# Router and down projection of four row tiles from split half floats, and a buffer handed over block by block

## What was changed

For tiles 3 to 6 the float32 row is no longer turned on TensorE. ScalarE rounds the row, scaled by its root mean square, to half floats; GpSimd scales the row once more into a float32 buffer and subtracts the half floats from it, which gives a second, low half float. Both go through a DMA transpose, and both lie in the space of ctx pieces that have been read. w is split in the same way, scaled by its size, which costs squares of w, two roots, and one pass of ScalarE and one of VectorE. TensorE multiplies high with high, high with low and low with high, all in half floats (24 instructions of 136 columns per tile); `pick` takes the scales out again. Tiles 0, 1, 2 and 7 stay as they were.

A piece of the second ctx block is now written into q2 as soon as the last tile of the first block has read that piece, and tiles 4 and 5 are multiplied piece by piece, side by side. The fill at the start has 22 multiplications in place of 27. The orders of all engines and of the loads are rewritten; of these only the later part of TensorE's is shown.

```diff
-    WARM = 27
+
+    SPLIT = (3, 4, 5, 6)
+    WHOLE = tuple(t for t in range(T) if t not in SPLIT)
+    LOW_ON_POOL = (3, 4, 5, 6)
+
+    REST = 2
+
+    TOP = 2.0 ** 15
+    WARM = 22
     PRE = 5
     assert ER == P and N == 2 * H and D == N and T == 8 and K == 8 and B == 2 and E == 8
...
-        SUM0, SUM1, NMEAN2, SQSUM, VAR2, INV2, COEF = range(7)
+        SUM0, SUM1, NMEAN2, SQSUM, VAR2, INV2, COEF, MS2, ROOT2, SCALE2, GAIN2 = range(11)
+
+
+        def x2_split(t):
+            return ctx_f[:, SPLIT.index(t), :].bitcast(F16)
+
+        def x2_split_T(t):
+            return ctx_f[:, len(SPLIT) + SPLIT.index(t), :].bitcast(F16).rearrange("p (k m) -> p k m", m=P)
...
+            def transpose_high(t):
+                sp.wait_ge(high_ready, SPLIT.index(t) + 1)
+                sp.dma_start_transpose(x2_split_T(t)[:, 0:K, :], x2_split(t)[:, 0:D]).then_inc(high_landed[t], 16)
+
+            def transpose_low(t):
+                sp.wait_ge(low_ready[t], 1)
+                sp.dma_start_transpose(x2_split_T(t)[:, K:2 * K, :], x2_split(t)[:, D:2 * D]).then_inc(low_landed[t], 16)
...
                 if b:
 
-                    pool.wait_ge(main_done, 2 * HEAD)
+                    if k == 0:
+                        pool.wait_ge(main_done, 2 * HEAD - 2)
+                    if k < K - 1:
+                        pool.wait_ge(block_free, max(1, k - REST + 1))
+                    else:
+                        pool.wait_ge(main_done, 2 * HEAD)
                 ts(low_bytes(q2[:, k, :]), ctx_f[:, n, :], r_s2, g_z2, ALU.mult, ALU.add).then_inc(q2_ready, 1)
...
+            def scale_x2(t):
+
+                pool.wait_ge(scale2_ready, SPLIT.index(t) + 1)
+                if t == LOW_ON_POOL[0]:
+                    pool.wait_ge(b_lo_ready, 1)
+                else:
+                    pool.wait_ge(low_ready[LOW_ON_POOL[LOW_ON_POOL.index(t) - 1]], 1)
+                link(ts(bT[:, :], x_all[:, t, :], ln2[:, SCALE2, t:t + 1], None, ALU.mult))
+
+            def low_part_of_x2(t):
+                pool.wait_ge(high_ready, SPLIT.index(t) + 1)
+                tt(x2_split(t)[:, D:2 * D], bT[:, :], x2_split(t)[:, 0:D], ALU.subtract).then_inc(low_ready[t], 1)
...
+            def square_w():
+
+                act.wait_ge(w_landed, 16)
+                nc.scalar.activation(unread3[:, :].rearrange("p (k e) -> p k e", e=E), wT[:, :, 0:E], ACT.Square,
+                                     accum_out=w_rows[:, W:W + 1])
+                nc.scalar.activation(unread2[:, :].rearrange("p (k e) -> p k e", e=ER), wT[:, :, E:W], ACT.Square,
+                                     accum_out=w_rows[:, W + 1:W + 2]).then_inc(w_squared, 1)
+
+            def high_part_of_w():
+                act.wait_ge(w_ready, 1)
+                act.wait_ge(w_scaled, 1)
+                nc.scalar.activation(w_split[:, 0, :, 0:E], wT[:, :, 0:E], ACT.Identity, scale=w_scale[:, 0:1])
+                nc.scalar.activation(w_split[:, 0, :, E:W], wT[:, :, E:W], ACT.Identity, scale=w_scale[:, 1:2]).then_inc(w_high_ready, 1)
+
+            def root2(t):
+                act.wait_ge(ms2_ready, SPLIT.index(t) + 1)
+                nc.scalar.activation(ln2[:, ROOT2, t:t + 1], ln2[:, MS2, t:t + 1], ACT.Sqrt, scale=N / TOP ** 2).then_inc(root2_ready, 1)
+
+            def high_part_of_x2(t):
+                act.wait_ge(scale2_ready, SPLIT.index(t) + 1)
+                if t == SPLIT[0]:
+
+                    act.wait_ge(q2_ready, K)
+                nc.scalar.activation(x2_split(t)[:, 0:D], x_all[:, t, :], ACT.Identity,
+                                     scale=ln2[:, SCALE2, t:t + 1]).then_inc(high_ready, 1)
...
+            def mean_square2(t):
+                dve.wait_ge(sq_ready, t + 1)
+                link(ts(col(VAR2, t), col(SQSUM, t), 1.0 / N, EPS, ALU.mult, ALU.add))
+                ts(col(MS2, t), col(NMEAN2, t), col(NMEAN2, t), col(VAR2, t), ALU.mult, ALU.add).then_inc(ms2_ready, 1)
+
+            def scale2(t):
+
+                mark(nc.vector.reciprocal(col(INV2, t), col(VAR2, t)))
+                dve.wait_ge(root2_ready, SPLIT.index(t) + 1)
+                nc.vector.reciprocal(col(SCALE2, t), col(ROOT2, t)).then_inc(scale2_ready, 1)
+
+            def gain2(t):
+                seen()
+                mark(ts(col(GAIN2, t), col(ROOT2, t), col(ROOT2, t), col(INV2, t), ALU.mult, ALU.mult))
+
+            def scales_of_w():
+                dve.wait_ge(w_root_ready, 1)
+                link(ts(w_size[:, :], w_root[:, :], 1e-18, None, ALU.max))
+                mark(ts(unscale[:, :], w_size[:, 0:1], w_size[:, 1:2], None, ALU.mult))
+                nc.vector.reciprocal(w_scale[:, :], w_size[:, :]).then_inc(w_scaled, 1)
+
+            def low_part_of_w():
+                dve.wait_ge(w_high_ready, 1)
+                stt(out=w_split[:, 1, :, 0:E], in0=wT[:, :, 0:E], scalar=w_scale[:, 0:1], in1=w_split[:, 0, :, 0:E],
+                    op0=ALU.mult, op1=ALU.subtract)
+                stt(out=w_split[:, 1, :, E:W], in0=wT[:, :, E:W], scalar=w_scale[:, 1:2], in1=w_split[:, 0, :, E:W],
+                    op0=ALU.mult, op1=ALU.subtract).then_inc(w_low_ready, 1)
...
             def block_product(t, k):
 
-                pe.wait_ge(q2_ready, k + 1)
-                if k == 0:
-                    pe.wait_ge(a1T_low, t + 1)
-                    if t == HEAD - 1:
-
+                first = 0 if t < HEAD else K
+                pe.wait_ge(q2_ready, first + k + 1)
+                if t < HEAD:
+                    if k == 0:
+                        pe.wait_ge(a1T_low, t + 1)
+                        if t == HEAD - 1:
+
+                            pe.wait_ge(a1T_high, t + 1)
+                    if k == K // 2:
                         pe.wait_ge(a1T_high, t + 1)
-                if k == K // 2:
-                    pe.wait_ge(a1T_high, t + 1)
-                if k == K - 1:
+                elif k == 0:
+                    pe.wait_ge(a1T_landed[t], 16)
+                    if t == HEAD:
+
+                        pe.wait_ge(joined, 6)
+                        pe.wait_ge(x2T_ready, 2 * len([u for u in WHOLE if u < 3]))
+                    else:
+                        pe.wait_ge(res_ready, 2)
+                if t == HEAD - 1 and k == REST:
+
+                    pe.wait_ge(rest_ready, 1)
+                    pe.wait_ge(q2_ready, K)
+                    add_rest(t, (0, 1))
+                elif t != HEAD - 1 and k == K - 1:
                     pe.wait_ge(rest_ready, 1)
                     add_rest(t, (0, 1))
                 for h in range(2):
                     last = product(t, h, k)
                     if k == K - 1:
                         last.then_inc(main_done, 1)
+                if t == HEAD - 1 and REST <= k < K - 1:
+                    last.then_inc(block_free, 1)
...
+
+            def logits_high(t):
+
+                pe.wait_ge(w_high_ready, 1)
+                pe.wait_ge(w_low_ready, 1)
+                logits_bank(t)
+                pe.wait_ge(high_landed[t], 16)
+                for k in range(K):
+                    for part in range(2):
+                        nc.tensor.matmul(banks[LOGIT[t]][:, 0:W], x2_split_T(t)[:, k, :], w_split[:, part, k, :],
+                                         start=(k == 0 and part == 0), stop=False)
+
+            def logits_low(t):
+
+                pe.wait_ge(low_landed[t], 16)
+                for k in range(K):
+                    last = nc.tensor.matmul(banks[LOGIT[t]][:, 0:W], x2_split_T(t)[:, K + k, :], w_split[:, 0, k, :],
+                                            start=False, stop=(k == K - 1))
+                last.then_inc(logits_done, 1)
...
+            logits(0, 1)
             block_product(3, 5)
-            logits(0, 0)
+            logits(1, 0)
             block_product(3, 6)
-            logits(0, 1)
             transpose_x2(2, 0)
             block_product(3, 7)
-            logits(1, 0)
             transpose_wh(0)
+            logits(1, 1)
             transpose_x2(2, 1)
-            logits(1, 1)
+            logits(2, 0)
             lora(0, 0)
-            transpose_x2(3, 0)
-            logits(2, 0)
+            block_product(4, 0)
             transpose_wh(1)
+            block_product(4, 1)
+            lora(0, 1)
+            block_product(4, 2)
             logits(2, 1)
-            lora(0, 1)
-            logits(3, 0)
-            transpose_x2(3, 1)
+            block_product(4, 3)
+            block_product(5, 0)
+            block_product(4, 4)
+            block_product(5, 1)
+            block_product(4, 5)
+            block_product(5, 2)
+            block_product(4, 6)
+            block_product(5, 3)
+            block_product(4, 7)
+            block_product(5, 4)
             lora(1, 0)
+            block_product(5, 5)
+            block_product(5, 6)
             transpose_wh(2)
+            block_product(5, 7)
+            half_product(6, 0, 0)
+            half_product(6, 0, 1)
+            half_product(6, 1, 0)
             lora(1, 1)
```

(268 more changed lines are left out.)

105 lines of the change are left out of this document (58 added, 47 removed).

## The program it belongs to

```python
def fake_quant(x, s, z):
    q = clip(round(x / s + z), 0, 255)
    return (q - z) * s

# x: (2, 512, 1024), ctx: (2, 1024, 1024), float32
x = x + fake_quant(layernorm(x), s1, z1) @ fake_quant(ctx, s2, z2)   # batched over 2
x2 = layernorm(x)
logits = x2 @ route_w.T                      # (.., 8 experts)
i = argmax(logits)                           # top 1
h = einsum("bsd,erd->bser", x2, A)           # 8 experts x rank 16
wh = (one_hot(i) * max(logits))[..., None] * h
out = x + einsum("bser,eor->bso", wh, Bw)
```

## Baseline

| | |
|---|---|
| time, median of 3 runs | 81.81 us (81.79 to 82.93) |
| profiled execution, its own time | 81.9 us |
| span of that execution | 80.1 us |
| TensorE (PE) busy | 75.0 us, 94% of the span |
| VectorE (DVE) busy | 58.2 us, 73% |
| ScalarE (ACT) busy | 49.7 us, 62% |
| GpSimd (POOL) busy | 39.1 us, 49% |
| granted TensorE clock | 9 tenths or more in all 40 slices |

### Its profile

One profiled execution on the slowest core, in us unless ns is written; L12 is line 12 of the kernel. 1 busy time (PEld: TensorE's weight loads), 2 busy tenths in 40 slices (PEclk: granted clock), 3 DMA queues, 4 the chain that ended last, 5 costly groups with the idle time before them and its releaser, 6 DMA issues.

```text
span 80.1 us, 1461 instructions
## 1 busy us (share of the span) xinstructions
PE 75.0 (94%) x445; PEld 50.5 (63%) x445; DVE 58.2 (73%) x200; ACT 49.7 (62%) x85; POOL 39.1 (49%) x70
## 2 busy tenths in 40 slices
PE   4999999999999999999999999999999999997920
PEld 1333555454466789999975566676677787995700
DVE  4488896878199995999898768536826744969870
ACT  4994767999769869999097078869607121911000
POOL 6972299958995989999998400521000000000000
PEclk9999999999999999999999999999999999999999
DMA  0799999999999999999314784600600600024595
GB/s 0 201 350 409 417 419 415 407 411 409 414 401 409 407 411 411 405 411 197 79 63 199 159 332 172 122 9 0 122 9 0 262 12 0 0 98 164 211 376 200
DMA packets 9704, 19.01 MB, mean 237 GB/s; under 512 B 4960, under 2 KB 4960, under 8 KB 9696
## 3 DMA queue, kind: packets, MB, share of 16 engines
q1 hardware_dynamic: 9552, 18.91, 65.4%
q10 hardware_dynamic: 144, 0.00, 0.1%
HBM read 13.67 MB, written 4.19 MB: 223 GB/s over the span
## 4 chain that ended last, share of the span: by engine, by line
PE 89%; DVE 6%; issue 1%; DVEq 0%
PE bank L711 35%; PE bank L775 19%; PE bank L801 13%; PE bank L762 9%; DVE x_all L577 4%; PE bank L794 4%; PE bank L796 3%; PE bank L795 3%; PE bank L697 2%; PE bank L781 1%; DVE warm L580 0%; DVE top_at L560 0%; DVE one_hot L563 0%; PE bank L753 0%; DVE top L559 0%
## 5 line engine op out<-in xcount | busy, mean ns | idle before, releaser
L711 PE MATMUL bank<-q,a1T 128*128 128x512 f16 x128 | 32.6, 379 | 0.0
L240 POOL TENSOR_SCALAR q<-ctx_f,fixed,given 128x1024 uint8<-128x1024 f32 x16 | 19.0, 1197 | 4.4 <-DMA ctx_f<-in_ctx_dram 4.1
L543 DVE SCALAR_TENSOR_TENSOR x_all<-bank,fixed,x_all 128x512 f32<-128x512 f32 x16 | 11.8, 746 | 9.2 <-PE bank L711 9.2
L711 PEld LDWEIGHTS bank<-q,a1T 128*128 128x128 f16 x128 | 11.9, 98 | 10.0 <-issue 1.6
L775 PEld LDWEIGHTS bank<-wT,x2T 128*128 128x128 f32 x128 | 16.6, 190 | 2.0 <-ACT x2T L377 0.5
L775 PE MATMUL bank<-wT,x2T 128*128 128x136 f32 x128 | 17.5, 280 | 0.0
L377 ACT COPY x2T<-bank 128x512 f32<-128x512 f32 x16 | 9.2, 578 | 6.4 <-PE bank L762 6.3
L577 DVE SCALAR_TENSOR_TENSOR x_all<-bank,offset,x_all 128x512 f32<-128x512 f32 x16 | 11.5, 748 | 1.7 <-PE bank L796 1.7
L801 PE MATMUL bank<-warm 128*128 128x512 f16 x35 | 10.7, 471 | 1.2 <-DVE warm L580 1.2
L383 ACT ACTIVATE unread<-x_all,ln 128x1024 bf16<-128x1024 f32 x8 | 9.2, 1148 | 3.2 <-DVE ln L548 3.2
L498 DVE BATCH_NORM_STATS2 stats<-x_all 128x6 f32<-128x512 f32 x16 | 10.5, 683 | 0.4 <-DMA x_all<-in_x_dram 0.3
(11 more groups left out here) (86 smaller groups left out, 87.5 us busy)
## 6 DMA issues: line engine op xcount, KB each, us to landing
ctx_f<-in_ctx_dram SPq DMA_DIRECT2D x16, 512.0 KB, 14.1
x_all<-in_x_dram SPq DMA_DIRECT2D x7, 512.0 KB, 14.2
out_dram<-x_all SPq DMA_DIRECT2D x6, 512.0 KB, 2.6
out_dram<-x_all SPq DMA_DIRECT2D x4, 256.0 KB, 2.1
wT<-in_down_dram SPq DMA_DIRECT2D x1, 544.0 KB, 13.4
x_all<-in_x_dram SPq DMA_DIRECT2D x2, 256.0 KB, 3.7
bT<-in_up_dram SPq DMA_DIRECT2D x1, 512.0 KB, 17.8
a1T<-a SPq DMA_TRANSPOSE x4, 3.1
```

Of the source, the lines that this page charges most:

```text
L240: ts(low_bytes(q2[:, k, :]), ctx_f[:, n, :], r_s2, g_z2, ALU.mult, ALU.add).then_inc(q2_ready, 1)
L543: stt(out=x_half(t, h), in0=banks[MAIN[t][h]][:, :], scalar=s12, in1=x_half(t, h), op0=ALU.mult, op1=ALU.add, accum_out=col(SUM0 + h, t)). ...
L711: return nc.tensor.matmul(banks[MAIN[t][h]][:, :], a1T[:, t, k, :], q2[:, k, H * h:H * h + H], start=(k == 0), stop=(k == K - 1))
```

## Expected

TensorE was taken to bound the kernel until past 66 us, VectorE's additions and the store from 72.80. Removing 11.0 us and adding 5.5 gains 5.5, perhaps half a microsecond from the fill, less 0.9: 77.2 us, range 74.8 to 80.3.

## On the chip

Change in run time: +2.4%.

The changed kernel takes 85.31 us, the median of four executions (83.95 to 86.08); beside it the kernel before took 82.03 us, median of four. The ratio is 1.0243 (95% interval 1.0176 to 1.0309): slower, though the interval does not rule out a loss of less than 2%, where 77.2 us was forecast. Two of the four executions, the profiled one among them (86.08 us, span 84.3 us), show a lower mean granted clock, 0.97 to 0.98, and the ratio is that of the other two (83.95 and 84.57 us).

A forecast was written before the change was run, and what follows sets the result against it.

The forecast's parts named there:

- GpSimd's work was to be hidden: GpSimd, tiles 3 to 6: side work done between about 44 and 59 us, before TensorE asks at about 64 us.
- the side work of four tiles: GpSimd's scaling and subtraction for four tiles in a row: 14.3 us, with each transpose landing 3.1 us later.
- The subtraction: GpSimd's subtraction for the low part: expected to cost as much as that for b, 2.36 us.
- the 0.9 us taken off for waits: Allowance subtracted from the forecast gain for waits and for the crowded VectorE: 0.9 us.
- The path to slower: Square, root, rounding, GpSimd and turning late each tile; TensorE waits some 2 us per low part; about 84 us; slower: 0.08.
- The gain on TensorE: TensorE, four tiles: 11.0 us of transposing and logits removed, 5.5 us of half-float products added, 5.5 us gained.
- The shorter fill: Fill at the start, with fewer multiplications: may give half a microsecond.

## Review

### Why the prediction was wrong

**The main cause.** The change is slower because GpSimd's scaling pass, written with a single operation (a product with a scalar), takes 2.85 us; with the subtraction's 2.14 us and the gaps between them that is 5.2 us a tile and more, one after the other for four tiles, from 45.8 to 67.4 us, and TensorE waits before each of the four products with a low part, 4.8 us in all. With a second operation that adds 0.0 and nothing else altered the same pass takes 1.12 us, the waits fall to 0.8 us, and the kernel takes 80.70 us (80.47 to 81.44), ratio to the kernel before 0.983 (0.976 to 0.990), against 85.31 us (83.95 to 86.08) and 1.024 (1.018 to 1.031) with the single operation. With the single operation kept, but the DMA transposes (turns) of the low parts made to wait for the high parts alone, so that nobody waits for the two passes, it takes 80.72 us, ratio 0.982 (0.976 to 0.988), which is the same within the intervals: a still faster pair of passes has nothing more to give that these runs can show.

**The step that failed: GpSimd's work was to be hidden.** The prediction priced the scaling at 1.2 us, from the quantising pass of the same instruction, and the side work of four tiles at 14.3 us (14.2 by its own rows), to end near 59 us, before TensorE asked for the last low part at about 64. In the change it ended at 67.4, and TensorE stood ready for that part at 69.5 and got it, turned, at 72.2. The quantising pass has two operations, the scaling had one. The subtraction was priced at 2.36 us and took 2.14, so that term was about right. Four passes at 2.85 instead of 1.2 us add 6.6 us, which is most of what lies between 59 and 67.4 us; the rest is the start at 45.8 instead of about 44 us. The "GPSIMD Engine Reference" of the Trainium skill, section "Engine selection", says that a one-input elementwise operation on GpSimd runs at roughly line rate and one with two inputs about twice as slow as on VectorE. For the two inputs the trace agrees roughly (2.14 us, where VectorE's like pass over the same tile, which also scales, took 1.28). For one input, taking as a measure the 1.14 us in which ScalarE rounds the same 128x1024 row, it agrees at 1.12 us with two operations and disagrees at 2.85 us with one, and the measurement decides.

**A second term was mis-sized: the 0.9 us taken off for waits.** With the scaling at 1.12 us, a little under its forecast price, the kernel still took 80.70 us and not 77.2, above the stated range, which ended at 80.3. The account below finds 4.8 us of added idle time there, where 0.9 us was taken off; so the scaling's price alone does not make the forecast right.

**The path to slower was named, and its price was close partly by luck.** It said that the chain up to the turned low parts would be late tile after tile, that TensorE would wait some 2 us before each low part, 8 us in all, and that the time would be about 84 us. The waits were 0.64, 0.32, 1.18 and 2.69 us, 4.8 in all, and other idle time and the lower clock made up the difference. The chance given to this path, 0.08, hung on one price taken from a row of a different form.

**The gain on TensorE was right.** 1.48 us of new products replace 2.74 us a tile of turning on TensorE and float32 logits, 5.0 us for four, where 5.5 was forecast.

**Where the rest of the forecast gain went.** Even with the scaling in two operations the kernel gains 1.7%, not 5.6%. An account of TensorE's time, in us, an estimate worked out from its rows in order of time, one profiled execution each (work is the number of instructions at the pace of back-to-back ones at 2.4 GHz; idle is from a group's start to the next group's, less its work; the stretch before 8.5 us, where the fill runs partly at the lower clock, left out of idle):

| | work | idle behind 8.5 us | span |
|---|---|---|---|
| before | 69.8 | 2.9 | 80.1 |
| the change | 63.5 | 13.4 | 84.3 |
| the change, scaling with two operations | 63.5 | 7.7 | 78.8 |

The change takes 6.3 us of work off TensorE, 1.1 of them from the shorter fill, and adds 10.5 us of idle time and lower clock: 4.2 us, the growth of the span. Of the 10.5 us, 5.5 are gaps before the low parts (the four gaps so counted are 0.81, 0.47, 1.35 and 2.87 us) and 1.8 the lower clock behind the last. With two operations 4.8 us of added idle time are left: 0.9 us before the first product, 0.6 on a piece of the first ctx block, 0.6 before the first product with b, 1.2 on pieces of the second ctx block, 1.0 before one low part, the remainder in small pieces. The one before a low part is a turn that stood in SyncE's fixed list behind a store: the low part was ready at 58.6 us, the turn was issued at 59.8 and took 4.6 us beside the store. No run took these pieces out one by one, so what each of them is worth stays open; with the last three ctx loads put ahead of the turns the gap on the last ctx pieces went, but TensorE stood 3.1 us for a turned tile instead and the kernel took 84.32 us.

**The shorter fill gave nothing like half a microsecond.** The first product began at 11.66 us instead of 11.84, though the fill is five multiplications, 1.1 us, shorter: TensorE waited 0.75 us for VectorE's copy of the turned tile, in front of which the new order puts statistics of tile 2.

**The clock.** No fall was forecast. Behind the 2.7 us of idle time before the last low part the profiled execution ran at a granted clock of 0.53 for 3.6 us, which cost 1.7 us. That the wait brought it on is likely and not proved: in all eight executions of the two runs without that wait (the scaling with two operations, and the turns that wait for the high parts alone) the mean clock was 0.99 or more, while with it two of four had 0.97 and 0.98. The lower clock does not make the change slower by itself: at mean clocks of 0.99 and 1.00 it took 84.57 and 83.95 us.

### What to carry to other kernels

A price carries over from one row to another only with the form: on GpSimd the same instruction over the same 128x1024 floats took 1.12 us with two operations and 2.85 us with one. When work leaves the engine that sets the end, add up the chain that has to deliver the new inputs, tile by tile, and compare its pace with when each input is asked for; here a pace of 5.2 us a tile on an engine at 49% share was enough to turn a gain into a loss. And on an engine with a fixed list, a piece of side work that has to wait holds up all behind it: the same low part on VectorE, at 1.28 us a tile, moved TensorE's wait to VectorE's picking of the expert (83.97 us, ratio 1.020) in the place where it was put; a turn behind a store, or behind three loads, did the same on SyncE's list.

### What was not expected of the hardware

- GpSimd's product with a scalar took 2.85 us with one operation, and 1.12 us with a second one that adds 0.0, whether the output is float32 or half float. Why, no run here shows.
- The same idle time did not always cost the clock: behind 2.7 us of waiting the profiled execution of the change fell to 0.53, while in the run with the loads put ahead of the turns TensorE stood for 3.1 us at 37 to 40 us and the profiled execution kept a mean granted clock of 1.00; the other three of that run showed 0.98, 0.97 and 0.96.
- A DMA turn of 128x1024 half floats, 3.2 us from issue to landing by the median of the change, took 4.7 us there, and 4.6 with the scaling in two operations, where a store was moved beside it. Behind three loads of 512 KB the turn of a quantised tile of the same size took 7.7 us.
